# The last expert stage as one loop over 16 tiles

**Profiler page.** The page is one execution under the profiler, slowest core; times in us unless marked ns, Lnnn a source line. Parts: engine busy times, 40 slices in busy tenths (PEclk is TensorE's granted clock), DMA queues, the critical chain, the costliest instruction groups (busy, mean ns, idle before and its releaser), DMA issues. The chain is left out here.

```text
span 3553.0 us, 73382 instructions
## 1 busy us (share of the span) xinstructions
PE 2939.1 (83%) x24982; PEld 2463.5 (69%) x24982; DVE 2338.1 (66%) x5027; ACT 1942.1 (55%) x4087; POOL 1196.9 (34%) x1163
## 2 busy tenths in 40 slices
PE   5888888699999997299962998975777778899977
PEld 3666666688888886289951777763655657788766
DVE  5777776566666664244644999988888874544287
ACT  3555555476666673055531666655878775224332
POOL 0000000244444441760436655535666661000010
PEclk9999999899999997599985999995989887899988
DMA  5200000000000000232322000000000000000001
GB/s 168 58 0 0 0 0 1 1 2 2 2 2 2 2 1 21 82 104 65 90 66 59 1 0 0 0 1 0 2 1 2 1 1 1 1 0 0 1 19 30
DMA packets 90213, 70.05 MB, mean 20 GB/s; under 512 B 15632, under 2 KB 82037, under 8 KB 89334
## 3 DMA queue, kind: packets, MB, share of 16 engines
q1 hardware_dynamic: 81782, 49.98, 4.9%
q0 software_dynamic: 8192, 16.79, 1.7%
HBM read 35.53 MB, written 31.20 MB: 19 GB/s over the span
## 5 line engine op out<-in xcount | busy, mean ns | idle before, releaser
L1294 POOL TENSOR_TENSOR a_qk<-a_qkv 128x2048 f32<-128x2048 f32 x64 | 235.4, 3679 | 170.1 <-ACT a_qkv L1269 170.0
L783 POOL TENSOR_TENSOR x_p<-x_p,x_rz 128x1232 f32<-128x1232 f32 x64 | 144.0, 2251 | 375.5 <-DVE x_rz L822 354.7
L1229 PE MATMUL a_ps_s<-a_qk,w_ident 128*128 128x256 f32 x1024 | 234.6, 383 | 2.2 <-POOL a_qk L1294 2.0
L1276 ACT ACTIVATE a_r<-a_o,w_a_rows 128x128 f32<-128x128 f32 x512 | 221.4, 525 | 2.1 <-DVE a_o L1320 2.1
L1229 PEld LDWEIGHTS a_ps_s<-a_qk,w_ident 128*128 128x128 f32 x1024 | 191.6, 192 | 28.7 <-POOL a_qk L1294 4.3
L764 POOL MEMSET x_one<- 128x1 f32 x1 | 0.1, 98 | 611.7 <-POOLq L96 611.7
L2109 POOL TENSOR_TENSOR f1c_xr<-f_hi,f_lo 128x512 f32<-128x512 f32 (+1 forms) x16 | 20.4, 1277 | 529.8 <-POOLq L96 421.2
L1078 POOL DMA_INDIRECT f_xT<-f_rows_out,f_index x128 | 120.8, 944 | 207.3 <-DMA f_rows_out<-f_earlier 120.8
L444 DVE TENSOR_REDUCE a_nmax<-a_ps_s 128x4 f32<-128x512 f32 x256 | 159.0, 684 | 47.9 <-PE a_ps_s L264 47.9
L829 DVE TENSOR_REDUCE x_top<-x_ps_s 128x16 f32<-128x1232 f32 x64 | 92.2, 1441 | 146.9 <-PE x_ps_s L599 146.9
L364 ACT ACTIVATE a_e<-a_ps_s 128x512 f32<-128x512 f32 x256 | 153.3, 603 | 58.9 <-PE a_ps_s L277 58.9
(11 more groups left out here) (455 smaller groups left out, 9400.6 us busy)
## 6 DMA issues: line engine op xcount, KB each, us to landing
f_rows_in<-a_zeros SPq DMA_DIRECT2D x142, 64.0 KB, 1.6
f_xin<-f_rows_in SPq DMA_DIRECT2D x142, 64.0 KB, 1.9
f_rows_out<-f_earlier SPq DMA_DIRECT2D x142, 64.0 KB
out<-x SPq DMA_DIRECT2D x16, 256.0 KB, 2.3
f_raw<-in_late_f SPq DMA_DIRECT2D x2, 1408.0 KB, 6.3
w_ctx<-in_ctx SPq DMA_DIRECT2D x1, 2464.0 KB
f_rows_in<-f_xn,f_index POOLq DMA_INDIRECT x128, 2.2
f_xT<-f_rows_out,f_index POOLq DMA_INDIRECT x128
```

Source lines behind the costliest of these rows:

```text
L783: nc.gpsimd.tensor_tensor(wide, wide, rz[:, :].unsqueeze(2).broadcast_to([P, HEADS, K]), ALU.mult).then_inc(p_ready, 1)
L1229: ins = nc.tensor.matmul(ps_s[u % 2][:, 0:HEADS * HEADS], c.ident[:, :], qk[:, u % 2, k, :, :], start=k == 0, stop=k == HD - 1)
L1276: ins = nc.scalar.activation(r[:, u % 2, :, :, a], o[:, u % 2, :, :].rearrange("p h d -> p d h"), ACT.Copy, scale=c.w["a1_rows"][:, a:a + 1])
L1294: nc.gpsimd.tensor_tensor(qk[:, u % 2, :, :, :], qkv[:, u, 0, :, :].unsqueeze(3).broadcast_to(full), qkv[:, u, 1, :, :].unsqueeze(2).broad ...
```

**Old kernel.**

| | before |
|---|---|
| time, median of 3 runs | 3566.88 us (3559.42 to 3568.7) |
| profiled execution, its own time | 3554.89 us |
| profiled execution, span | 3553.0 us |
| granted TensorE clock, mean over the span | 0.916 |
| busy: PE / PEld | 2939.1 us (83%) / 2463.5 us (69%) |
| busy: DVE / ACT / POOL | 2338.1 us (66%) / 1942.1 us (55%) / 1196.9 us (34%) |

**Computes.**

```python
logits = jnp.einsum('bsh,he->bse', x, router_w) + router_b + load_balancer
rw, sel = jax.lax.top_k(logits, K)                      # K = 2 of 4
rw = jax.nn.softmax(rw, axis=-1)
e0 = jax.nn.silu(x @ sw_w1) * (x @ sw_w3) @ sw_w2       # 128 -> 512 -> 128
eq = x @ me_eq_w + me_eq_b
sym = (eq @ me_wv + me_bv) @ me_wo + me_bo
e1 = jax.nn.gelu(sym @ me_c1w + me_c1b, approximate=False) @ me_c2w + me_c2b   # 256 hidden
syn = x @ ce_syn_w + ce_syn_b
attn = (syn @ ce_wv + ce_bv) @ ce_wo + ce_bo
h2 = _layer_norm(syn + attn, ce_n1g, ce_n1b)
ff = jax.nn.relu(h2 @ ce_f1w + ce_f1b) @ ce_f2w + ce_f2b
h2 = _layer_norm(h2 + ff, ce_n2g, ce_n2b)
e2 = h2 @ ce_gen_w + ce_gen_b
e3 = jax.nn.gelu(x @ ml_w1 + ml_b1, approximate=False) @ ml_w2 + ml_b2         # 512 hidden
stack = jnp.stack([e0, e1, e2, e3], axis=2)
gathered = jnp.take_along_axis(stack, sel[..., None], axis=2)
return (rw[..., None] * gathered).sum(axis=2)           # added to the residual stream
```

**Patch.** The five stages become one, `expert_tiles`: 16 passes of a loop written out in full, each of which does one tile's three two-layer experts, the first half of its normed chain, the second half of the tile before and the routing of the tile four ahead (the routing weights come for four tiles at once). The high and low parts live in rings of six tiles, and the intermediate results have one buffer each (`hid_a`, `hid_b`, `hid_d`, `ff`). The chain's residual `h2 + ff` was an accumulating product with the identity on TensorE (L2040); now GpSimd computes it from the normalised rows, with the norm's scale and shift laid out as two new inputs. GpSimd also takes over the normalising and the low part from VectorE, and its sum of high and low parts falls away, since the chain's first product reads the unsplit transposed rows. Each layer norm's small operations run once for two halves. Of the new function, the allocations, most of the semaphores and the bodies of the products (as before) are left out here, and so are the removed functions, which stand above.

```diff
-        c.f1_hi, c.f1_lo = sb("hi", [D, B, P], F32R), sb("lo", [D, B, P], F32R)
-        c.stage = "f1r"
-        route(c)
-        f = c.f1
-        c.stage = "f1a"
-        hidden_expert(c, 0, ACT.Silu, "sw_1", "sw_3", None, f["sw_2"], None)
-        c.stage = "f1b"
-        hidden_expert(c, 1, ACT.Gelu, "me", None, c.f1_me_b, f["c2"], c.f1_rows["c2b"])
-        c.stage = "f1d"
-        hidden_expert(c, 3, ACT.Gelu, "ml_1", None, f["ml_b1"], f["ml_2"], c.f1_rows["ml_b2"])
-        c.stage = "f1c"
-        normed_expert(c, 2)
+        c.stage = "f1t"
+        expert_tiles(c)
...
+def expert_tiles(c):
+    ...
+        sg, hid_a, hid_b, hid_d = (sb(n, [P, k, N]) for n, k in (("sg", 2), ("hid_a", 4), ("hid_b", 2), ("hid_d", 4)))
+        ff, hT = sb("ff", [P, 2, N]), sb("hT", [D, 2, N])
+        full, rows = sb("full", [P, 2, T, D]), sb("rows", [P, 2, T, D])
+        res, base, yb = sb("res", [P, T, D]), sb("base", [P, D]), sb("yb", [P, T, D])
+        ...
+        ps_g, ps_u, ps_y, ps_r = ([ps(f"ps_{n}{i}") for i in range(2)] for n in "guyr")
+        ...
+        GATES = 12
+        ...
+        def routed(t):
+
+            if t < 0:
+                return (0,)
+            return ((1, 2, 3) if t == 0 else ()) + ((t + 4,) if t + 4 < NT else ())
+        ...
+            def route(r, t):
+                pe.wait_ge(xn_ready, r + 1)
+                wait(pe, hi_ready, r)
+                wait(pe, xT_ready, r)
+                wait(pe, full_ready[0], t + 1)
+                for i in range(T):
+                    ins = nc.tensor.transpose(ps_r[0][:, i * P:i * P + P], xn[:, r % 2, i, :], c.ident[:, :])
+                ins.then_inc(xT_ps, 1)
+                pe.wait_ge(xT_ready, r + 1)
+                wait(pe, lg_done, r)
+                wait(pe, full_ready[1], t)
+                for i in range(T):
+                    ins = nc.tensor.matmul(ps_r[1][:, i * E:i * E + E], xT[:, r % RING, i, :], f["router"][:, :], start=True, stop=True)
+                ins.then_inc(r_ps, 1)
+        ...
+            for t in range(NT + 1):
+                if t < NT:
+                    pe.wait_ge(hi_ready, known(t))
+                    pe.wait_ge(xT_ready, known(t))
+                    wait(pe, full_ready[0], t)
+        ...
+                if t:
+                    pe.wait_ge(g_free, GATES * t)
+                    pe.wait_ge(lg_done, known(t))
+                    wait(pe, full_ready[1], t - 1)
+        ...
+                if t < NT:
+                    pe.wait_ge(lo_ready, t + 1)
+                    for n in range(4):
+                        gate("sw_1", n, t, n)
+                        wait(pe, a_ready, 4 * t + n - 1)
+                        if n < 2:
+                            wait(pe, h_ready[n], t - n)
+                        product(ps_u[n % 2][:, :], "sw_3", n, t).then_inc(u_ps, 1)
+                    if t == 0:
+                        for r in routed(0)[:3]:
+                            route(r, 0)
+                    pe.wait_ge(a_ready, 4 * t + 4)
+                    wait(pe, y_done[0], 2 * t)
+                    down(0, hid_a, f["sw_2"], 4)
+                    for n in range(2):
+                        gate("me", n, t, 4 + n)
+                    for n in range(4):
+                        gate("ml_1", n, t, 6 + n)
+                    pe.wait_ge(g_free, GATES * t + 6)
+                    wait(pe, y_done[1], early(t))
+                    down(1, hid_b, f["c2"], 2)
+                    pe.wait_ge(g_free, GATES * t + 10)
+                    pe.wait_ge(y_done[0], 2 * t + 1)
+                    down(0, hid_d, f["ml_2"], 4)
+                    pe.wait_ge(rows_ready[0], t + 1)
+                    turned(ps_u[0], 0)
+                if t:
+                    pe.wait_ge(rows_ready[1], t)
+                    pe.wait_ge(a_ready, min(4 * t + 4, 4 * NT))
+                    turned(ps_u[1], 1)
+                if t < NT:
+                    for r in routed(t)[-1:] if t else routed(0)[3:]:
+                        route(r, t)
+                    pe.wait_ge(h_ready[0], t + 1)
+                    for n in range(2):
+                        pe.wait_ge(g_free, GATES * t + 9 + n)
+                        nc.tensor.matmul(ps_g[n][:, :], f["f1"][:, n, :], hT[:, 0, :], start=True, stop=True).then_inc(g_ps, 1)
+                if t:
+                    pe.wait_ge(h_ready[1], t)
+                    wait(pe, y_done[1], late(t - 1))
+                    for i in range(T):
+                        ins = nc.tensor.matmul(ps_y[1][:, i * P:i * P + P], hT[:, 1, i * P:i * P + P], f["gen"][:, :], start=True, stop=True)
+                    ins.then_inc(y_ps[1], 1)
+        ...
+            def gated(t, use, out, func, **bias):
+                act.wait_ge(g_ps, GATES * t + use + 1)
+                nc.scalar.activation(out, ps_g[use % 2][:, :], func, **bias).then_inc(g_free, 1)
+
+        ...
+            def parts(r):
+                act.wait_ge(xT_ps, r + 1)
+                wait(act, g_ps, GATES * (r - RING) + 10)
+                wait(act, lo_ready, r - RING + 1)
+                wait(act, pre_ps[0], r - RING + 1)
+                nc.scalar.activation(wide(hi, r % RING), ps_r[0][:, :], ACT.Copy).then_inc(hi_ready, 1)
+                nc.scalar.activation(wide(xT, r % RING), ps_r[0][:, :], ACT.Copy).then_inc(xT_ready, 1)
+        ...
+            for t in range(NT + 1):
+                if t < NT:
+                    for n in range(4):
+                        wait(act, a_ready, 4 * t + n - 1)
+                        gated(t, n, sg[:, n % 2, :], ACT.Silu)
+                    if t == 0:
+                        for r in routed(0)[:3]:
+                            parts(r)
+                    if t % 4 == 0:
+                        act.wait_ge(dif_ready, t // 4 + 1)
+                        nc.scalar.activation(e[:, :, :], dif[:, :, :], ACT.Exp).then_inc(exp_done, 1)
+                    wait(act, y_ps[1], early(t - 1) + 1 if t else 0)
+                    for n in range(2):
+                        gated(t, 4 + n, hid_b[:, n, :], ACT.Gelu, bias=c.f1_me_b[:, n:n + 1])
+                    wait(act, y_ps[0], 2 * t)
+                    for n in range(4):
+                        gated(t, 6 + n, hid_d[:, n, :], ACT.Gelu, bias=f["ml_b1"][:, n:n + 1])
+                act.wait_ge(var_ready, t + 1)
+                first, last = (0 if t < NT else 1), (2 if t else 1)
+                nc.scalar.activation(root[:, first:last, :], vpe[:, first:last, :], ACT.Sqrt).then_inc(root_ready, 1)
+                if t < NT:
+                    shifted(t, 0)
+                if t:
+                    shifted(t - 1, 1)
+                if t < NT:
+                    for r in routed(t)[-1:] if t else routed(0)[3:]:
+                        parts(r)
+                    wait(act, pre_ps[1], t)
+                    for n in range(2):
+                        gated(t, 10 + n, ff[:, n, :], ACT.Relu, bias=f["f1b"][:, n:n + 1])
+        ...
+
+            def normal(r):
+                wait(pool, xT_ps, r - 1)
+        ...
+            def low(r):
+                pool.wait_ge(hi_ready, r + 1)
+                pool.wait_ge(xT_ready, r + 1)
+                nc.gpsimd.tensor_tensor(wide(lo, r % RING), wide(xT, r % RING), wide(hi, r % RING).bitcast(F32),
+                                        ALU.subtract).then_inc(lo_ready, 1)
+        ...
+            for t in range(NT):
+        ...
+                    low(3)
+                elif t + 4 < NT:
+                    normal(t + 4)
+                if t == 0:
+                    pool.wait_ge(base_ready, 1)
+                pool.wait_ge(rows_ready[0], t + 1)
+                wait(pool, full_ready[1], t)
+                nc.gpsimd.tensor_tensor(res[:, :, :], rows[:, 0, :, :], f["n1g_rows"][:, :].unsqueeze(1).broadcast_to([P, T, D]),
+                                        ALU.mult).then_inc(scaled, 1)
+                pool.wait_ge(scaled, t + 1)
+                nc.gpsimd.tensor_tensor(res[:, :, :], res[:, :, :], base[:, :].unsqueeze(1).broadcast_to([P, T, D]),
+                                        ALU.add).then_inc(res_ready, 1)
+                if t + 4 < NT:
+                    low(t + 4)
+        ...
+            def generated(s):
+                dve.wait_ge(y_ps[1], late(s) + 1)
+                dve.wait_ge(d_done, min(s + 2, NT))
+                with_bias(1, "genb")
+                dve.wait_ge(y_done[1], late(s) + 1)
+                weighted(s, 2, yb).then_inc(x_done, 1)
+        ...
+            for t in range(NT + 2):
+                if 2 <= t:
+                    generated(t - 2)
+                if t < NT:
+                    summed(t, 0, c.f1_rows["ce"][:, :].unsqueeze(1).broadcast_to([P, T, D]))
+                    if t and t % 4 == 0:
+                        scores(t // 4)
+                    moments(t, 0)
+                    product(t, 0)
+                if 0 < t <= NT:
+                    dve.wait_ge(res_ready, t)
+                    summed(t - 1, 1, res[:, :, :])
```

(242 more changed lines are left out.)

246 lines of the change are left out of this document (42 added, 204 removed).

**Outcome.** New time over old: 1.0122, so slower.

The change made the kernel slower: 3612.54 us, median of 7 runs (3599.33 to 3618.89), against 3568.43 us before (8 runs). The ratio is 1.0122, with a 95% interval of 1.0105 to 1.0139. The forecast was 3533 us, 3490 to 3568.

What follows compares the result with a forecast made beforehand. TensorE was taken to set the pace: 27.4 us of work and 4 us of waits a tile, 502 us for 16, plus 25 us, gives 527 against 559 us, so 3566.9 becomes about 3533 us, range 3490 to 3568.

Steps and rivals of the forecast that it cites:

- TensorE's work, 27.4 us a tile: Merged loop: TensorE's 484.8 us busy less 27.0 us identity products and 20 us routing leaves 438 us, 27.4 a tile.
- The waits, estimated at 4 us a tile: Single buffers and fixed order give waits back to each tile; 4 us a tile, making 31.4 us, 502 us for 16.
- the last gated product: Second layer of the Silu expert waits for VectorE's last product, 1 us a tile.
- Gelu's table: Tables for Silu, Gelu and Sqrt change in each tile; some of that shows before Gelu, 1 us.
- the copies of the routed tile: Router product waits for two copies of 591 ns behind two shifts on ScalarE, about 2 us.
- The fourth, the rows: Rows of two layer norms, eight times 343 ns, come late for the turning, "perhaps"; no wait given for it.
- The clock: Expert products fill TensorE's gaps and routing runs at full clock, saving 20 us; a lower clock appears only in the slower case.
- The start and the end of the loop, 25 us: The first tile's four routings in series and the last tile's chain add some 25 us.
- The rival case: Waits of 8 us a tile and clock 0.88: 36 us a tile, 601 us, about 3609 us; chance of slower 0.12.

**Why the prediction was wrong.**

The main cause: in each tile TensorE stops four times, and after the stops near the turning of the rows its clock falls to 1.2 GHz. A tile in which a later tile is routed as well took 37.9 us (36.2 to 37.9 in eleven such tiles): 27.4 us of work at full clock, 5.7 us of waits and, as what is left, 4.8 us lost at half clock. From the first tile's turning (3051.1 us) to the last one's (3585.4 us) a tile took 35.6 us on average, and the loop as a whole (3007.9 to 3607.6 us) took 600 us. The five separate stages had taken 559 us, 34.9 us a tile with everything in it. The largest single source is GpSimd's residual (the sum `h2 + ff` of the chain, which the change took from TensorE), which ran while VectorE wrote the rows and slowed them from 2.1 to 4.2 us. Starting it later, by one wait, took the kernel from 3612.5 to 3550.5 us, 0.33% faster than before (0.22 to 0.43%).

- **TensorE's work, 27.4 us a tile: right.** The prediction took TensorE's busy time in the five stages, 484.8 us, less 27.0 us for the identity products and 20 us that routing saves at full clock. With the residual delayed, the router's product moved back and the tables loaded early, the tile took 28.49 us with 1.09 us of waits. That it fits to 0.1 us is in part luck, since the normed stage was counted as it ran, at a clock of 0.88.
- **The waits, estimated at 4 us a tile: too small.** Three were foreseen: 1 us for the last gated product (0.85 measured), 1 us for Gelu's table (1.42), 2 us for the copies of the routed tile (1.18). The fourth, the rows, was named with a "perhaps" and no price, and was the longest, 2.28 us. The step that failed there took VectorE's eight rows at 343 ns each, as in a stage where GpSimd did little, although the change puts GpSimd's work right beside them; they took 596 ns each.
- **The clock: the step that failed most.** The forecast charged the waits at their length and everything else at full clock, so that lost clock stood at nothing. The middle of the loop had a clock of 0.89: some 75 of 340 us at half speed, which costs about 3.5 to 4 us in each of nine tiles (an estimate), twice the 1.7 us by which the waits were too small. Delaying the residual gave back 58 to 62 us, of which the shorter wait explains 31 at most. Filling the wait with products that nobody reads, without making the rows any earlier, gave 17 to 24 us and a clock of 0.95. Moving the router's product out of the way of its 1.18 us wait gave 40 to 44 us and a clock of 0.96.
- **The start and the end of the loop, 25 us: nearly right.** 600 us less 16 times 35.6 us leaves some 30 us. A slip of 2 us is in the forecast's own sum, which gives 3535 us and not 3533.
- **The rival case named the right mechanism, and its number was in part luck.** It said that the kernel gets slower if the waits come to 8 us a tile and the clock falls to 0.88: 36 us a tile, about 3609 us, at a chance of 0.12. Measured were 35.6 us a tile, a clock of 0.89 in the middle and 3612.5 us. But 27.4 and 8 are already 35.4, so its 36 leaves 0.6 us for the clock, where the tile above lost 4.8, while the waits were 5.7 us and not 8. The two errors nearly cancelled.
- **The merging itself did not make the kernel slower.** The merged loop with the three waits taken away (residual later, router's product later, tables early) ran in 3495.7 us, 1.8% faster than before. ScalarE's three table loads per tile, 3.85 us, cost 23 to 27 us where they showed on TensorE; loading them early left the kernel slower than before (3585.8 us).

How GpSimd slows VectorE is told by the Trainium skill, page SBUF — State Buffer, section "SBUF: two separate sides": the two share a pair of ports, and a VectorE operation in a two-port mode, or with two inputs in SBUF, and a GpSimd operation exclude each other for a whole instruction. The traces agree: the longest row took 1420 ns, 1.08 us more than the usual 342 ns and so less than one GpSimd operation of 1297 ns, and when the residual was moved, the weighted sums, which read two SBUF inputs, took 3.81 us in place of 1.14. In which mode the rows ran, no trace here shows.

Left open: which waits the clock bears. The sum of the idle time does not decide it: from 3100 to 3440 us TensorE was idle for 42.4 us with the residual later and for 43.4 us with the tables loaded early, and the clock was 0.97 and 0.89. Of the two waits near the turning, 2.28 and 1.18 us, taking away either one brought the clock to 0.96 or more; taking away the 1.42 us wait, which lies elsewhere in the tile, left it at 0.89. In the last tiles the 2.27 us wait for the rows stood alone there and the clock stayed full with the change, while with the tables early, or in routed tiles with the router's product moved back, the same wait brought a stretch of half clock. Nothing was run to tell these apart. Nor was the 1.18 us wait told apart from the router's four-column products behind it, which were moved together with it.

**What to carry to other kernels.**

When stages are merged into one loop with single buffers, list the waits of the busiest engine tile by tile, and price each twice: what it lasts, and the half-clock stretch that can follow on TensorE. Waits that lie close together come first: here, taking away either of two such waits gained 40 to 62 us, and taking away one that stood elsewhere 23 to 27 us. Before moving work to GpSimd, look at what VectorE does at that moment and who waits for it; the same work was harmless a few microseconds later, where nobody did.

**What the runs showed of the hardware.**

The same normalising of 128x128 fp32 took 793 ns on GpSimd and 342 ns on VectorE. Extra work made a kernel faster: eight products per tile, 2.09 us, placed in TensorE's wait for the rows, which came no earlier for it, saved 17 to 24 us, with the clock up from 0.89 to 0.95. ScalarE's table load took 1.28 us each time, and Gelu began within 0.01 us of its end (load at 3255.34 us, Gelu at 3256.63 us).
